# A four-layer transformer kernel: low latent rows beside the high ones, the root's bias, the last chunk's turn and the first head's casts

## The chip, the cores and the metric

One core of one Trainium2 chip. The metric is device time in microseconds (us) of the whole program; before the change it is 725.24 us, the median of 3 runs (724.01 to 726.54).

## The reference, cut to what matters

Two layers over 1024 tokens of width 256, each an attention and a feed-forward part with a residual. Layer 0 has a linear attention with squared scores and a mixture of experts; layer 1 has a multi-head attention with low-rank latents (192 columns for the queries, 64 for keys and values) and a gated feed-forward part. What the change touches:

```python
# layer 0 attention: each head's 16 q and 16 k values are normalised
q = _layer_norm(x * gamma + beta)            # rsqrt(var + 1e-5), so a root with a bias
x = x + attention0(...)                      # then a layer norm of x for the router and the experts
# layer 1 attention, H = 16 heads, DN = 128, DR = 64, Q_RANK = 192, KV_RANK = 64
q_latent, kv_latent = x @ wq_down, x @ wkv_down
q_c = (q_latent @ wq_nope).reshape(b, t, H, DN)
q_r = apply_rope((q_latent @ wq_rope).reshape(b, t, H, DR))
k_c = (kv_latent @ wk_nope).reshape(b, t, H, DN)
k_r = apply_rope((kv_latent @ wk_rope).reshape(b, t, H, DR))
scores = einsum('bthd,bshd->bhts', [q_c, q_r], [k_c, k_r]) / sqrt(192)   # causal, softmax
out = einsum('bhts,bshd->bthd', softmax(scores), kv_latent @ wv_up) @ wo
```

## The kernel before, in words

Every engine has its own program, written out by hand; they meet at counting semaphores (`wait_ge`, `then_inc`). Products need near-fp32 precision, so each operand is split into a high fp32r part and a low rest, and `mm3` (L150) makes three matmuls of each product: high by high, high by low, low by high. PSUM is one tensor `PS` of eight banks of 512 columns.

**Layer 0, start.** For each of 8 token tiles PE makes q and k (one bank, `qk_bank`, banks 2 to 7) and v (banks 0, 1), L1613 to L1628. ACT squares q and k (L1371), DVE sums the squares (L1477) and adds the constant eps (L1479), ACT takes the root of two tiles at a time (L1377, L1378), DVE takes the reciprocal (L1482) and multiplies q and k by it into `YX` (L1485). POOL wraps each tile (L424) and makes key features (L419, 128x1920). Then PE turns tile 0 (`l0_turn`, L1631), ACT copies the turned rows (`act_turned`, L1379), and a loop over chunks c runs scores, state, turns and features (L1633 to L1655). The state of chunk 0 (L349) writes a ring bank that waits for all eight tiles of `YX` (`l0_z` 8, L286).

**Layer 0, end.** After the loop PE has two pairs of the next layer norm's transposes (`ln_pe`, L209), then the last chunk's turn and output product (`l0_wo_turn`, `l0_wo`), then the other two pairs. DVE has three pairs of normalisations (L199), one low part (L223), then `dve_x1` (L492, with the statistics of the last pair), the last normalisation and three low parts. The router's logits follow.

**Layer 1, latents.** PE makes the latents, turned, in four banks: bank row block m = 0 holds query rows 0 to 127, m = 1 holds query rows 128 to 191 in partitions 0 to 63 (QROWS) and the 64 key-value rows in partitions 64 to 127 (KVROWS). ACT casts the high parts `LTH` and copies `LTF`; DVE makes the low parts `LTL` (L657). With contraction tiles kt = 0, 1 a product over the 192 query rows takes 6 matmuls of 512 columns a bank.

**Layer 1, unrotated part.** Eight products q = 0 to 7 (`l1_unrotated`), each of two banks, 12 matmuls; POOL splits the weights of each (`un_split`, L685, L687) after the product before it; ACT drains the even ones (L715), DVE the odd ones (L717) into `QT`. Between them ACT and DVE split the rotary weights (L647, L648, L662, L664), with product 1 drained before and product 3 after them on DVE.

**Layer 1, projection and rotation.** For each of 8 token tiles PE makes queries (12 matmuls) and keys (6), `l1_project`; DVE multiplies them by the rotary table into `TQ` and `TK` (L746, L749), which have one buffer each; POOL adds the halves into `QTOK`, `KTOK` (L758); PE turns them (`l1_transpose`, L771), ACT copies them out (L782, L788). PE's order is: project tile t, turn tile t - 1. The last tile's key sum is DVE's (L1552).

**First head.** ACT, DVE and POOL then split the first head's queries and keys (`QH`, `QL`, `KH`, `KL`) and POOL splits `KVHL`; PE begins the first scores (`a_scores`) after all of it. Two query tiles' scores use banks 0, 1 and 2, 3. A loop over 16 heads follows, then the output projection and the feed-forward part, which the change leaves alone.

## Time and profile before

| | |
|---|---|
| timed runs | 724.01, 725.24, 726.54 us |
| profiled execution | 723.73 us, its span 722.0 us |
| busy | PE 669.3 us (93%), DVE 498.6, ACT 409.0, POOL 344.2 |
| mean granted TensorE clock | 0.969 |
| chain that ended last, by engine | PE 81%, DVE 9%, ACT 4%, issue 3%, POOL 1%, DMA 1% |

All times of single instructions are of the profiled execution, in us from the start of its span. In a row of a timeline the first number is the start, the second the time to the end of the (merged) instructions, "x" their count, and in brackets the idle time before and what ended it. A matmul's end is modelled, and neighbours overlap: the distance between two starts is what one costs in a row of them. PEclk 1.00 is 2.4 GHz, 0.50 is 1.2 GHz.

### The profile page before, as it was taken

Reading aid. Unit: us, or ns where it says so; the run is one execution under the profiler, and the core shown is the slowest. Engines: PE = TensorE matmul, PEld = TensorE weight load, DVE = VectorE, ACT = ScalarE, POOL = GpSimd, SP = SyncE. Lnnn points to the kernel's source line nnn. Section 1 sums busy time; section 2 is a strip of 40 time slices with the busy share of each in tenths; the row PEclk is TensorE's granted clock in tenths of the full one; section 3 lists DMA queues with packets and bytes.
Section 4 is the critical chain, followed back from the end, with each engine's and each line's share of the span. In section 5 each row is a group of like instructions: output and inputs, shape, how many; then the busy total and the mean of one; then the engine's idle time right before and its main releaser. Section 6 shows DMA issues by size and latency. Waiting matters only on the chain.

```text
span 722.0 us, 14347 instructions
## 1 busy us (share of the span) xinstructions
PE 669.3 (93%) x4838; PEld 580.7 (80%) x4838; DVE 498.6 (69%) x918; ACT 409.0 (57%) x847; POOL 344.2 (48%) x334
## 2 busy tenths in 40 slices
PE   3979998699999998899959999999999999998998
PEld 3658887488999987678848889988898899887887
DVE  3485773499788872458766878878888878836563
ACT  5335554465666623425567777777777777721440
POOL 5246644334344340338855365748475665634210
PEclk9788999999999999999979999999999999999999
DMA  4006000691000000000000000000000000310001
GB/s 163 1 20 275 2 3 2 201 224 58 0 0 0 0 2 0 1 0 1 1 0 1 16 16 31 15 15 15 15 15 15 29 7 22 123 40 1 1 7 52
DMA packets 9674, 25.08 MB, mean 35 GB/s; under 512 B 3424, under 2 KB 7136, under 8 KB 8928
## 3 DMA queue, kind: packets, MB, share of 16 engines
q1 hardware_dynamic: 9632, 24.51, 10.8%
q8 instruction: 27, 0.44, 0.3%
q14 instruction: 15, 0.12, 0.1%
HBM read 23.40 MB, written 1.11 MB: 34 GB/s over the span
## 4 chain that ended last, share of the span: by engine, by line
PE 81%; DVE 9%; ACT 4%; issue 3%; POOL 1%; DMA 1%; SPq 0%; DVEq 0%; ACTq 0%; POOLq 0%
PE PS L153 11%; PE PS L154 10%; PE PS L155 10%; PE PS L863 9%; PE PS L850 6%; PE PS L845 6%; PE PS L846 5%; PE PS L876 5%; PE PS L874 5%; PE PS L597 2%; PE PS L304 2%; PE PS L771 2%; PE PS L849 1%; PE PS L209 1%; PE PS L317 1%
## 5 line engine op out<-in xcount | busy, mean ns | idle before, releaser
L888 DVE TENSOR_TENSOR PTL<-PS,PTH 128x512 fp32r<-128x512 f32 x192 | 100.3, 551 | 24.1 <-ACT PTH L883 24.0
L933 DVE TENSOR_REDUCE RT<-PS 128x1 f32<-128x1024 f32 (+7 forms) x128 | 96.5, 754 | 21.6 <-PE PS L850 19.5
L927 ACT ACTIVATE P<-PS,RT 128x1024 f32<-128x1024 f32 (+7 forms) x128 | 95.5, 751 | 18.4 <-DVE RT L933 17.5
L883 ACT CAST PTH<-PS 128x512 fp32r<-128x512 f32 x192 | 83.9, 484 | 32.8 <-PE PS L863 32.7
L845 PE MATMUL PS<-KH,QH 128*128 128x512 f32 x192 | 73.3, 382 | 7.0 <-DVE KL L1560 6.0
L863 PE MATMUL PS<-IDF,P 128*128 128x128 f32 x576 | 76.7, 273 | 0.1
L850 PE MATMUL PS<-KH,QL 128*128 128x512 f32 x192 | 72.4, 377 | 0.0
L863 PEld LDWEIGHTS PS<-IDF,P 128*128 128x128 f32 x576 | 65.7, 140 | 5.2 <-ACT P L927 0.4
L846 PE MATMUL PS<-KL,QH 128*128 128x512 f32 x192 | 67.3, 350 | 0.0
L874 PE MATMUL PS<-PTH,KVHL 128*128 128x512 f32 x192 | 66.4, 350 | 0.9 <-DVE QT L946 0.5
L570 DVE SCALAR_TENSOR_TENSOR X<-PS,CMB,X 128x256 f32<-128x256 f32 x160 | 65.4, 476 | 0.0
L876 PE MATMUL PS<-PTL,KVHL 128*128 128x512 f32 x192 | 63.4, 347 | 0.0
L907 POOL CAST QH<-QT 128x1024 fp32r (+1 forms) x15 | 15.6, 1040 | 78.3 <-PE PS L850 72.5
L153 PE MATMUL PS<-DNH,AH 128*128 128x256 f32 x160 | 46.4, 290 | 2.6 <-DVE X L570 2.1
L845 PEld LDWEIGHTS PS<-KH,QH 128*128 128x128 f32 x192 | 36.9, 192 | 14.1 <-issue 6.3
L154 PE MATMUL PS<-DNL,AH 128*128 128x256 f32 x160 | 45.2, 283 | 0.0
L155 PE MATMUL PS<-DNH,AL 128*128 128x256 f32 x160 | 45.2, 282 | 0.0
L549 ACT ACTIVATE RELU<-PS 128x512 f32<-128x512 f32 x40 | 23.6, 590 | 36.6 <-PE PS L155 36.6
L850 PEld LDWEIGHTS PS<-KH,QL 128*128 128x128 f32 x192 | 36.8, 192 | 4.2
L874 PEld LDWEIGHTS PS<-PTH,KVHL 128*128 128x128 f32 x192 | 36.3, 189 | 4.5 <-DVE PTL L888 1.1
L560 DVE TENSOR_TENSOR AL<-RELU,AH 128x512 fp32r<-128x512 f32 x40 | 27.4, 691 | 17.6 <-ACT RELU L555 17.6
L846 PEld LDWEIGHTS PS<-KL,QH 128*128 128x128 f32 x192 | 37.1, 193 | 3.1
(269 smaller groups left out, 1845.9 us busy)
## 6 DMA issues: line engine op xcount, KB each, us to landing
RLB<-sums SPq DMA_DIRECT2D x16, 256.0 KB, 3.3
WO<-in_wo SPq DMA_DIRECT2D x1, 3072.0 KB, 29.3
UP<-in_up SPq DMA_DIRECT2D x1, 2560.0 KB, 9.7
DOWN<-in_down SPq DMA_DIRECT2D x1, 2560.0 KB, 15.4
WQN<-in_wqn SPq DMA_DIRECT2D x1, 1536.0 KB, 6.4
...
```

The source lines that it names most:

```text
L153: nc.tensor.matmul(o, lh, rh, start=start, stop=False)
L154: nc.tensor.matmul(o, lh, rl, start=False, stop=False)
L155: return nc.tensor.matmul(o, ll, rh, start=False, stop=stop)
L845: nc.tensor.matmul(o, QH[:, p, tile(tt)], KH[:, p, n0:n1], start=True, stop=False)
L846: nc.tensor.matmul(o, QH[:, p, tile(tt)], KL[:, p, n0:n1], start=False, stop=False)
L850: last = nc.tensor.matmul(o, QL[:, p, tile(tt)], KH[:, p, n0:n1], start=False, stop=True)
L863: last = nc.tensor.transpose(PS[:, PT_BANKS + n % 3, tile(tt % HIGH)], p_rows(tt)[:, tile(sb)], IDF[:, :])
L874: nc.tensor.matmul(PS[:, O_BANK, cols], KVHL[:, sb, :], PTH[:, n % 4, cols], start=(sb == 0), stop=False, skip_group_check=True)
L876: nc.tensor.matmul(PS[:, O_BANK, cols], KVHL[:, sb, :], PTL[:, n % 4, cols], start=False, stop=(n in (NT - 1, GROUPS - 1)), skip_group_che ...
L888: nc.vector.tensor_tensor(PTL[:, n % 4, cols], pt_bank(n), f(PTH[:, n % 4, cols]), ALU.subtract)\
L927: nc.scalar.activation(p_rows(tt)[:, 0:(tt + 1) * P], s_view(i), ACT.Exp, bias=NM[:, c:c + 1], accum_out=LS[:, c:c + 1]).then_inc(sem("a_p ...
L933: nc.vector.tensor_reduce(NM[:, c:c + 1], s_view(i), axis=AX.X, op=ALU.max, negate=True).then_inc(sem("a_m"), 1)
```

## The change

- Root: the constant is no longer added by DVE; it is the bias operand of ACT's root. Tile 0's turn moves on PE from behind the eight tiles to behind tile 5, and its copies on ACT behind the root of tiles 4 and 5.
- Layer 0, end: the last chunk's turn and product stand ahead of the layer norm's transposes; DVE's `dve_x1` ahead of the third normalisation.
- Latents: the second contraction tile holds the query rows' high part and, in the partitions that the key-value rows had, their low part; the key-value rows stand likewise in `LTL`. Weights are doubled in the other 64 partitions. A query product takes 5 matmuls for 6, a key product 2 for 3. ACT has one more half-height cast for each of two column blocks, DVE one more subtraction for each, ACT two more copies of the weight products, DVE three subtractions for two and two memsets for the rotary weights; POOL has one memset less.
- Last tile's turn: groups go to banks 4, 2, 5, 3 for 0, 1, 2, 3 and start when the tile before is wholly drained; ACT drains groups 0 and 2, casts the first head's last columns, then drains groups 1 and 3. PE waits for those at the second query tile's scores only.
- First head: POOL casts the two pieces of `KH` that ACT cast, ahead of its `KVHL` split.

```diff
...
@@ -611,7 +611,8 @@
-                nc.scalar.copy(WRN[0:QR - P, 1, cols], PS[0:QR - P, 2 + half, :]).then_inc(sem("wn"), 1)
+                for rows in (QROWS, KVROWS):
+                    nc.scalar.copy(WRN[rows, 1, cols], PS[QROWS, 2 + half, :]).then_inc(sem("wn"), 1)
@@ -641,7 +642,10 @@
-                    nc.scalar.copy(LTH[:, m, cols], PS[:, 4 + 2 * m + n, :]).then_inc(sem("lth"), 1)
+                        for part, rows in ((LTH, QROWS), (LTL, KVROWS)):
+                            nc.scalar.copy(part[rows, 1, cols], PS[rows, 6 + n, :]).then_inc(sem("lth"), 1)
+                    else:
+                        nc.scalar.copy(LTH[:, 0, cols], PS[:, 4 + n, :]).then_inc(sem("lth"), 1)
         def l1_rotary_hi(act):
@@ -651,38 +655,44 @@
         def l1_latents_dve(dve):
             for n in range(2):
-                for m in range(2):
-                    dve.wait_ge(sem("lth"), 2 * n + m + 1)
-                    cols = slice(512 * n, 512 * n + 512)
-                    nc.vector.tensor_tensor(LTL[:, m, cols], PS[:, 4 + 2 * m + n, :], f(LTH[:, m, cols]), ALU.subtract)\
-                        .then_inc(sem("ltl"), 1)
+                cols = slice(512 * n, 512 * n + 512)
+                dve.wait_ge(sem("lth"), 3 * n + 1)
+                nc.vector.tensor_tensor(LTL[:, 0, cols], PS[:, 4 + n, :], f(LTH[:, 0, cols]), ALU.subtract)\
+                    .then_inc(sem("ltl"), 1)
+                dve.wait_ge(sem("lth"), 3 * n + 3)
+                nc.vector.tensor_tensor(LTH[KVROWS, 1, cols], PS[QROWS, 6 + n, :], f(LTH[QROWS, 1, cols]), ALU.subtract)\
+                    .then_inc(sem("ltl"), 1)
+                nc.vector.tensor_tensor(LTL[QROWS, 1, cols], PS[KVROWS, 6 + n, :], f(LTL[KVROWS, 1, cols]), ALU.subtract)\
+                    .then_inc(sem("ltl"), 1)
         def l1_rotary_lo(dve):
-            nc.vector.tensor_tensor(WRNL[:, :, 0:H1 * DR], WRN[:, :, 0:H1 * DR], f(WRH1[:]), ALU.subtract)\
-                .then_inc(sem("rw_lo"), 1)
-            nc.vector.tensor_tensor(WKRL[:], WKR[:], f(WKRH[:]), ALU.subtract).then_inc(sem("rw_lo"), 1)
+            for kt, rows in ((0, slice(0, P)), (1, QROWS)):
+                nc.vector.tensor_tensor(WRNL[rows, kt, 0:H1 * DR], WRN[rows, kt, 0:H1 * DR], f(WRH1[rows, kt]),
+                                        ALU.subtract).then_inc(sem("rw_lo"), 1)
+            nc.vector.tensor_tensor(WKRL[KVROWS], WKR[KVROWS], f(WKRH[KVROWS]), ALU.subtract).then_inc(sem("rw_lo"), 1)
+            nc.vector.memset(f(WRNL[KVROWS, 1, 0:H1 * DR]), 0.0).then_inc(sem("rw_lo"), 1)
+            nc.vector.memset(f(WKRL[QROWS]), 0.0).then_inc(sem("rw_lo"), 1)
         def l1_kv(pe):
-            pe.wait_ge(sem("ltl"), 4)
+            pe.wait_ge(sem("ltl"), 6)
         def un_split(pool, q):
-            pool.wait_ge(sem("wn"), 4)
+            pool.wait_ge(sem("wn"), 6)
-                nc.gpsimd.memset(f(UNH[:, :, 1]), 0.0).then_inc(sem("un_0"), 1)
-                pool.wait_ge(sem("un_0"), 2)
+                pool.wait_ge(sem("un_0"), 1)
-                nc.gpsimd.tensor_copy(UNH[rows, q % 2, kt], src[rows, kt]).then_inc(sem("un_hi"), 1)
+                nc.gpsimd.tensor_copy(UNH[:, q % 2, kt], src[:, kt]).then_inc(sem("un_hi"), 1)
@@ -696,14 +706,14 @@
-                pe.wait_ge(sem("un_0"), 2)
+                pe.wait_ge(sem("un_0"), 1)
             for n in range(2):
-                for kt in range(2):
-                    last = mm3(un_banks(q)[:, n, :], (UNH[:, q % 2, kt], UNL[:, q % 2, kt]),
-                               (LTH[:, kt, cols], LTL[:, kt, cols]), start=(kt == 0), stop=(kt == 1))
+                mm3(un_banks(q)[:, n, :], (UNH[:, q % 2, 0], UNL[:, q % 2, 0]), (LTH[:, 0, cols], LTL[:, 0, cols]), stop=False)
+                nc.tensor.matmul(un_banks(q)[:, n, :], UNH[:, q % 2, 1], LTH[:, 1, cols], start=False, stop=False)
+                last = nc.tensor.matmul(un_banks(q)[:, n, :], UNL[:, q % 2, 1], LTH[:, 1, cols], start=False, stop=True)
         def l1_unrotated_out(eng, q):
@@ -722,15 +732,17 @@
-                for kt in range(2):
-                    last = mm3(PS[:, 4 + b, :], (LTH[:, kt, tile(tt)], LTL[:, kt, tile(tt)]),
-                               (WRH1[:, kt, cols], WRNL[:, kt, cols]), start=(kt == 0), stop=(kt == 1))
+                mm3(PS[:, 4 + b, :], (LTH[:, 0, tile(tt)], LTL[:, 0, tile(tt)]), (WRH1[:, 0, cols], WRNL[:, 0, cols]),
+                    stop=False)
+                nc.tensor.matmul(PS[:, 4 + b, :], LTH[:, 1, tile(tt)], WRH1[:, 1, cols], start=False, stop=False)
+                last = nc.tensor.matmul(PS[:, 4 + b, :], LTH[:, 1, tile(tt)], WRNL[:, 1, cols], start=False, stop=True)
-                last = mm3(PS[:, 6 + b, :], (LTH[:, 1, tile(tt)], LTL[:, 1, tile(tt)]), (WKRH[:, cols], WKRL[:, cols]))
+                nc.tensor.matmul(PS[:, 6 + b, :], LTL[:, 1, tile(tt)], WKRH[:, cols], start=True, stop=False)
+                last = nc.tensor.matmul(PS[:, 6 + b, :], LTL[:, 1, tile(tt)], WKRL[:, cols], start=False, stop=True)
         def l1_rotate(dve, tt):
@@ -758,22 +770,28 @@
+        def turn_bank(tt, g):
+            return (4, 2, 5, 3)[g] if tt == NT - 1 else g
         def l1_transpose(pe, tt):
-                if tt:
+                if tt == NT - 1:
+                    pe.wait_ge(sem("qk_t"), 4 * tt)
+                elif tt:
-                    last = nc.tensor.transpose(PS[:, g, i * P:(i + 1) * P], src[:, tt % 2, col:col + P], IDF[:, :])
+                    last = nc.tensor.transpose(PS[:, turn_bank(tt, g), tile(i)], src[:, tt % 2, col:col + P], IDF[:, :])
-        def l1_transposed(act, tt):
-            for g in range(4):
-                src = PS[:, g, :].rearrange("p (q t) -> p q t", q=4)
+        def l1_transposed(act, tt, groups=range(4)):
+            for g in groups:
+                src = PS[:, turn_bank(tt, g), :].rearrange("p (q t) -> p q t", q=4)
@@ -827,6 +845,8 @@
         def a_scores(pe, h, p, i):
+            if i == 1 and isinstance(h, int) and h == 0:
+                pe.wait_ge(sem("qk_t"), 4 * NT)
@@ -1321,11 +1341,19 @@
+            pool.wait_ge(sem("q_sum"), NT)
+            pool.wait_ge(sem("k_sum"), NT - 1)
+            pool.wait_ge(sem("q_tr"), 2 * NT - 2)
+            nc.gpsimd.tensor_copy(KH[KVROWS, 0, :], f(LTL[KVROWS, 1, :])).then_inc(sem("k_hi0"), 1)
+            pool.wait_ge(sem("k_hi0"), 1)
+            pool.wait_ge(sem("qk_t"), 4 * (NT - 1))
+            nc.gpsimd.tensor_copy(KH[0:DR, 0, SOFAR], KT[0:DR, 0, SOFAR]).then_inc(sem("k_hi0"), 1)
+            pool.wait_ge(sem("k_hi0"), 2)
-            pool.wait_ge(sem("k_hi"), 2)
+            pool.wait_ge(sem("k_hi"), 1)
@@ -1374,9 +1402,14 @@
-                nc.scalar.activation(SD[:, r, 0:H0], VS[:, r, 0:H0], ACT.Sqrt, scale=1.0).then_inc(sem("l0_sd"), 1)
-                nc.scalar.activation(SD[:, r, H0:], VS[:, r, H0:], ACT.Sqrt, scale=1.0 / D0).then_inc(sem("l0_sd"), 1)
-            act_turned(act, 0)
+                if j == 0:
+                    act.wait_ge(sem("ld_cst"), 16)
+                nc.scalar.activation(SD[:, r, 0:H0], VS[:, r, 0:H0], ACT.Sqrt, bias=CST[:, 80:81], scale=1.0)\
+                    .then_inc(sem("l0_sd"), 1)
+                nc.scalar.activation(SD[:, r, H0:], VS[:, r, H0:], ACT.Sqrt, bias=CST[:, 81:82], scale=1.0 / D0)\
+                    .then_inc(sem("l0_sd"), 1)
+                if j == 2:
+                    act_turned(act, 0)
...
@@ -1410,19 +1442,16 @@
-            act.wait_ge(sem("q_tr"), 2 * NT - 2)
-            nc.scalar.copy(KH[KVROWS, 0, :], f(LTH[KVROWS, 1, :])).then_inc(sem("k_hi"), 1)
-            nc.scalar.copy(KH[0:DR, 0, SOFAR], KT[0:DR, 0, SOFAR]).then_inc(sem("a_hi0"), 1)
-            l1_transposed(act, NT - 1)
-            act.wait_ge(sem("qk_t"), 4 * NT)
+            l1_transposed(act, NT - 1, (0, 2))
+            act.wait_ge(sem("qk_t"), 4 * NT - 2)
-            nc.scalar.copy(KH[0:KVR, 1, :], f(LTH[KVROWS, 1, :])).then_inc(sem("k_hi"), 1)
-            act.wait_ge(sem("k_hi"), 2)
+            l1_transposed(act, NT - 1, (1, 3))
+            act.wait_ge(sem("q_tr"), 2 * NT)
+            nc.scalar.copy(KH[0:KVR, 1, :], f(LTL[KVROWS, 1, :])).then_inc(sem("k_hi"), 1)
             def one(h, p, first=False, final=False):
@@ -1474,9 +1503,7 @@
-                    nc.vector.reduce_sum(VS[:, tt], SQ[:, tt % 2], axis=AX.X).then_inc(sem("l0_vr0"), 1)
-                    dve.wait_ge(sem("l0_vr0"), tt + 1)
-                    nc.vector.tensor_tensor(VS[:, tt], VS[:, tt], CST[:, 80:112], ALU.add).then_inc(sem("l0_vs"), 1)
+                    nc.vector.reduce_sum(VS[:, tt], SQ[:, tt % 2], axis=AX.X).then_inc(sem("l0_vs"), 1)
@@ -1501,13 +1528,15 @@
-            for j in range(3):
-                ln_dve_norm(dve, 1, j)
+            ln_dve_norm(dve, 1, 0)
+            ln_dve_norm(dve, 1, 1)
+            dve_x1(dve, NT - 1)
-            dve_x1(dve, NT - 1)
+            ln_dve_norm(dve, 1, 2)
+            ln_dve_lo(dve, 1, LN1_BANKS, 1)
-            for j in range(1, 4):
-                ln_dve_lo(dve, 1, LN1_BANKS, j)
+            ln_dve_lo(dve, 1, LN1_BANKS, 2)
+            ln_dve_lo(dve, 1, LN1_BANKS, 3)
@@ -1551,16 +1580,21 @@
-            nc.vector.tensor_copy(KL[KVROWS, 0, :], f(LTL[KVROWS, 1, :])).then_inc(sem("k_lo"), 1)
-            for cols, hi, lo in ((SOFAR, "a_hi0", "a_lo0"), (tile(NT - 1), "a_hi", "a_lo")):
-                dve.wait_ge(sem(hi), 2)
-                nc.vector.tensor_tensor(QL[:, 0, cols], QT[:, 0, cols], f(QH[:, 0, cols]), ALU.subtract)\
-                    .then_inc(sem(lo), 1)
-                nc.vector.tensor_tensor(KL[0:DR, 0, cols], KT[0:DR, 0, cols], f(KH[0:DR, 0, cols]), ALU.subtract)\
-                    .then_inc(sem(lo), 1)
+            nc.vector.tensor_copy(KL[KVROWS, 0, :], f(LTL[QROWS, 1, :])).then_inc(sem("k_lo"), 1)
+            dve.wait_ge(sem("a_hi0"), 1)
+            nc.vector.tensor_tensor(QL[:, 0, SOFAR], QT[:, 0, SOFAR], f(QH[:, 0, SOFAR]), ALU.subtract)\
+                .then_inc(sem("a_lo0"), 1)
+            dve.wait_ge(sem("k_hi0"), 2)
+            nc.vector.tensor_tensor(KL[0:DR, 0, SOFAR], KT[0:DR, 0, SOFAR], f(KH[0:DR, 0, SOFAR]), ALU.subtract)\
+                .then_inc(sem("a_lo0"), 1)
+            last = tile(NT - 1)
+            dve.wait_ge(sem("a_hi"), 2)
+            nc.vector.tensor_tensor(QL[:, 0, last], QT[:, 0, last], f(QH[:, 0, last]), ALU.subtract).then_inc(sem("a_lo"), 1)
+            nc.vector.tensor_tensor(KL[0:DR, 0, last], KT[0:DR, 0, last], f(KH[0:DR, 0, last]), ALU.subtract)\
+                .then_inc(sem("a_lo"), 1)
-            nc.vector.tensor_copy(KL[0:KVR, 1, :], f(LTL[KVROWS, 1, :])).then_inc(sem("k_lo"), 1)
+            nc.vector.tensor_copy(KL[0:KVR, 1, :], f(LTL[QROWS, 1, :])).then_inc(sem("k_lo"), 1)
             def one(h, p, first=False, final=False):
@@ -1626,10 +1660,11 @@
-            pe.wait_ge(sem("ones"), 4)
-            l0_turn(pe, 0, 0)
-            l0_turn(pe, 0, 1)
+                if tt == 5:
+                    pe.wait_ge(sem("ones"), 4)
+                    l0_turn(pe, 0, 0)
+                    l0_turn(pe, 0, 1)
@@ -1653,10 +1688,10 @@
+            l0_wo_turn(pe, NT - 1)
+            l0_wo(pe, NT - 1)
-            l0_wo_turn(pe, NT - 1)
-            l0_wo(pe, NT - 1)
...
@@ -1707,8 +1742,7 @@
-            pe.wait_ge(sem("k_hi"), 1)
-            pe.wait_ge(sem("qk_t"), 4 * NT)
+            pe.wait_ge(sem("k_hi0"), 2)
             def one(h, p, first=False, final=False):
...
@@ -1801,10 +1835,10 @@
-    wqr[0], wqr[1, :QR - P] = q[:P], q[P:]
+    wqr[0], wqr[1, :QR - P], wqr[1, QR - P:] = q[:P], q[P:], q[P:]
-    wkr[P - KVR:] = i["L1_attn_wk_rope"].reshape(KVR, H1, DR)[:, :, order]
+    wkr[:KVR] = wkr[P - KVR:] = i["L1_attn_wk_rope"].reshape(KVR, H1, DR)[:, :, order]
```

## Rows read from the trace of the kernel before

**Rows 1.** Windows: stretch, its length, PE busy (instructions), clock, DMA share, GB/s.
```profile
51.40:61.20 9.80, 8.90 (x96) 0.57 0.81 324
61.20:126.00 64.80, 60.52 (x1137) 1.00 0.09 35
317.70:361.40 43.70, 42.38 (x236) 1.00 0.00 1
```
**Rows 2.** Timelines of POOL, DVE and PE at the start of layer 0.
```profile
32.57 3.67 POOL L419 TENSOR_TENSOR FK<-YX 128x1920 f32<-128x1920 f32 x1
...
32.78 3.51 DVE L1479 TENSOR_TENSOR VS<-VS,CST 128x32 f32<-128x32 f32 x1
...
45.32 1.03 PE L296 MATMUL PS<-IDF,YX 128*128 128x128 f32 x8
...
49.13 0.68 DVE L1477 TENSOR_REDUCE VS<-SQ 128x32 f32<-128x512 f32 x1
...
51.03 1.22 DVE L1485 TENSOR_TENSOR YX<-PS,SD 128x480 f32<-128x480 f32 x2
...
53.44 1.83 PE L349 MATMUL PS<-FK,VA 128*32 128x120 f32 x32
```
**Rows 3.** Timelines of PE and DVE at the end of layer 0's attention.
```profile
130.33 1.13 PE L380 MATMUL PS<-WO,OT 128*128 128x256 f32 x4 [0.73 <-ACT OT L412]
...
132.50 0.30 DVE L178 BATCH_NORM_AGGREGATE MV<-STAT 128x2 f32<-128x6 f32 x2
133.89 0.78 DVE L199 TENSOR_SCALAR XN<-X,MV,RSTD 128x256 f32<-128x256 f32 x2 [1.09 <-POOL RSTD L188]
134.59 1.28 DVE L223 TENSOR_TENSOR XTL<-PS,XTH 128x512 fp32r<-128x512 f32 x2
...
135.42 1.08 PE L209 MATMUL PS<-IDF,XN 128*128 128x128 f32 x4 [3.52 <-DVE XTL L223]
```
**Rows 4.** Timelines of ACT and PE where the latents end.
```profile
290.40 0.59 ACT L644 CAST LTH<-PS 128x512 fp32r<-128x512 f32 x1
...
291.76 0.62 PE L153 MATMUL PS<-LTH,UNH 128*128 128x512 f32 x1 [2.01 <-DVE LTL L657]
```
**Rows 5.** Timelines of POOL and DVE in the unrotated part.
```profile
302.86 1.22 POOL L685 CAST UNH<-WRN 128x128 fp32r<-128x128 f32 x1 [1.89 <-PE PS L155]
...
305.45 2.47 DVE L717 TENSOR_SCALAR QT<-PS 64x1024 f32<-64x1024 f32 x2 [0.29 <-PE PS L155]
```
**Rows 6.** Chain that ended last, start and length, in the projection.
```profile
339.29 1.75 PE PS L771 x16
341.04 0.23 PE PS L153
```
**Rows 7.** Timelines of DVE, PE and POOL in the projection.
```profile
337.96 1.23 DVE L746 TENSOR_TENSOR TQ<-PS,ROPE 128x1024 f32<-128x1024 f32 x1 [1.10 <-PE PS L155]
...
340.00 1.04 PE L771 MATMUL PS<-IDF,KTOK 128*128 128x128 f32 x8
...
342.82 2.41 POOL L758 TENSOR_TENSOR KTOK<-TK 128x1024 f32<-128x1024 f32 x1
...
343.84 1.22 DVE L746 TENSOR_TENSOR TQ<-PS,ROPE 128x1024 f32<-128x1024 f32 x1 [1.13 <-PE PS L155]
```
**Rows 8.** Timelines of POOL, DVE and PE before the first head's scores.
```profile
366.21 1.68 POOL L1325 CAST KVHL<-KV 128x512 fp32r<-128x512 f32 x1
367.97 1.59 POOL L1327 TENSOR_TENSOR KVHL<-KV,KVHL 128x512 fp32r<-128x512 f32 x1
...
367.45 0.99 DVE L1554 CAST KL<-LTL 64x1024 fp32r<-64x1024 f32 x1
...
374.50 0.69 DVE L1563 CAST KL<-LTL 64x1024 fp32r<-64x1024 f32 x1
...
374.62 0.77 PE L845 MATMUL PS<-KH,QH 128*128 128x512 f32 x1 [6.05 <-DVE KL L1560]
...
379.10 1.03 POOL L911 CAST KH<-KT 64x1024 fp32r<-64x1024 f32 x1 [0.17 <-POOL QL L909]
```

13 lines of the change are left out of this document (6 added, 7 removed).

## The prediction

> **What bounds the kernel now.** I read the chain that ended last first: it is PE for 81% of the span. So a matmul removed counts where PE is the limit, and the gaps of PE count everywhere. Then I read windows by stage for the places that the change touches, and the timelines of all engines there. The reader is to see five places. At the start of layer 0 PE has done its eight tiles and two turns by about 46.4 and stands idle until tile 0's turned rows are copied; the state of chunk 0 follows at 53.44 [rows 2]. PE then works at a mean clock of 0.57 up to 61.2, and at 1.00 after it [rows 1]. At the end of layer 0 it waits 3.52 us for the last normalisation [rows 3], at the end of the latents 2.01 us for a low part [rows 4]. In the projection it is busy 42.38 of 43.70 us at full clock [rows 1], so it is the limit there. Ahead of the first head it waits 6.05 us [rows 8]. The experts (136 to 259) and the heads (375 to 627) are not edited; their work follows PE's, so I let them shift whole.
>
> **Root, and tile 0's turn.** DVE's addition of the constant to 32 columns took 3.51 us where POOL's FK product ran from 32.57 to 36.24 [rows 2]: it ended only with it. Two of the eight additions are of that kind, but most of that time is cover: PE, at 2.96 us a tile, ends tile 7 no sooner for it. What counts is the tail. From the start of the last sum (49.13) to the end of the last YX (51.03 + 1.22 = 52.25) it is 3.1 us, 0.2 of it the addition [rows 2]. After: PE ends tile 7 at 45.5 + 1.0 = 46.5, since tile 0's turn (1.03 us, [rows 2]) now stands before tiles 6 and 7; the square takes 0.6, so the last sum starts at 47.2 and YX ends at 47.2 + 2.9 = 50.1. The state waits for exactly that and starts at 50.1 instead of 53.5 [rows 2]: **3.4 us**. Scores of chunk 0 need only tiles 4 and 5 of YX and the copies on ACT, both there by 46.4, and are off the path. The moved copies stand on ACT ahead of the squares of tile 6; they start at about 41.3 and take 1.1, while tile 6 ends at 43.4: no cost. If DVE's sums or reciprocals wait for POOL's second FK product (up to about 43.4) the last sum is still not touched.
> The clock: PE's gap becomes 50.1 - 47.5 = 2.6 us instead of 5. On the path from the state to chunk 1's features there are about 7 us of PE work at 1.2 GHz; they could be 2.5 us shorter, or not at all. I take the middle, **1.2 us**, between 0 and 2.5.
>
> **End of layer 0.** The last output product follows the first pair of transposes: it starts at 128.1 + 0.65 = 128.75 instead of 130.33, so the statistics end at 132.80 - 1.58 = 131.2 [rows 3]. DVE then has a low part, a normalisation, another low part and the last normalisation, at 0.64 and about 0.68 each [rows 3]: 131.2 + 2.6 = 133.8, and the last transposes start at 133.95 instead of 135.42: **1.5 us**. POOL's root (1.1 us after the statistics) is ready by then; the load of layer 1's weights on SP, released by the same sum, starts 1.6 us sooner, and nothing needs it for 100 us. The clock fell in this 3.52 us gap; now no gap is over 2 us. The six logit matmuls at half clock cost 1.2 us more than at full clock; I take a third, **0.4 us**, between 0 and 1.2.
>
> **Latents and the unrotated part.** Behind the last latent ACT has one cast more (0.6), DVE one subtraction more (0.64, the price of a 128x512 one in [rows 3]): PE starts 1.25 us later than 291.76 [rows 4]. The extra copies of the weight products end well before POOL needs them. A product loses 2 of 12 matmuls at 0.23 us [rows 6], 0.46, and eight of them 3.7 us. But its drain by DVE takes 2.47 us [rows 5], and the next odd product may start only after it: 2.47 + 2.28 + 0.1 for two products is 4.85 us, against 4.56 of PE, so the second half is bound by DVE. In front of it DVE has three subtractions, together as long as the two before, and two memsets of 1024 columns. No memset of DVE is in the trace; the nearest row is the cast of 64x1024, 0.69 us [rows 8], and the far one the subtraction of as many, 1.2: I take 0.6 each started back to back, 1.2 in all, for it is a one-input operation. So product 3 is drained 1.2 us later than its matmuls allow. POOL's split of product 4's weights meets DVE's subtractions as before, when a cast of 0.29 took 1.22 us [rows 5]. Worked through, product 7 ends 0 to 1.4 us sooner, by how long PE stays at half clock behind its longer gap; I take **0.8 us**.
>
> **Projection.** A tile loses 4 of 18 matmuls, 0.91 us: PE would need 5.88 - 0.91 = 4.97 us a tile (18 matmuls of 0.23 and 1.75 of turns, [rows 6]; rotations start at 337.96 and 343.84, [rows 7]). That is not what it gets. Follow one tile: its rotation starts at 337.96, POOL's key sum ends at 342.82 + 2.41 = 345.23, 7.27 us later [rows 7]. Now the keys may be turned (0.1 for the handoff). From the start of that turn to the next rotation are 3.84 us (340.00 to 343.84, [rows 7]), less the two query matmuls that fall away, 0.46: 3.38, and 0.1 since PE stood idle. PE turns tile t between projecting t + 1 and t + 2, so this circle of 7.27 + 0.1 + 3.38 + 0.1 = 10.85 us serves two tiles: **5.43 us a tile** instead of 5.88. The single buffer TQ gives a bound of 5.0 and DVE one of 4.7, so they are slack. The first rotation gains 0.2, the first distance 0.6 (5.57 to 5.0), the other six 0.45 each, 2.7; in sum **3.4 us**, against 6.2 if PE were the limit.
>
> **Last turn and first head.** Late next are DVE and POOL. POOL's first cast started at 366.21 beside DVE's key sum and took 1.68 us, ending 0.45 after that sum; DVE's next cast, 0.69 by itself, took 0.99 [rows 8]. So they take turns, and of two waiting the other engine comes next. After: from the sum's end at +1.2 (from POOL's start of casting, before 366.21) POOL has 0.9 (KH, by 1.03 less what overlaps, [rows 8]), 0.85, 0.5, 1.15, DVE 0.55, 1.0, 1.0, 0.2, 0.2, all with two SBUF inputs or a one-input cast in SBUF: in sum 6.35. PE needs both ends, since it still waits for KVHL. Scores start at 1.2 + 6.35 + 0.1 = 7.65 after that point; before, at 374.62 - 366.21 = 8.41: **0.8 us**. ACT's path, shorter by three casts and two drains, is ready some 2 us before. Waiting for the whole of the tile before costs the last turn nothing visible: ACT's drain and POOL's sum end together. If DVE and POOL did not exclude each other, scores would start at about 4.4: 4.0 us. That is the other end. The second query tile's scores wait for groups 1 and 3, drained 2 us before.
> The Trainium skill (GPSIMD Engine Reference, section 8, Key points) says that POOL shares its SBUF interfaces with VectorE and contends with instructions that have two SBUF inputs or run in a 2-port mode; section 4.1 of it advises VectorE for elementwise work. By that rule all nine steps exclude each other, which gives the 0.8 and not the 4.0; the trace agrees at 366.21 and at 32.57.
>
> **Sum.** 3.4 + 1.2 + 1.5 + 0.4 + 0.8 + 3.4 + 0.8 = 11.5 us. The profiled execution of 723.73 us becomes 712.2; it lies 1.5 under the median of the runs, 725.24, so the median becomes **713.7 us**, 1.6% less. All bounds low: 3.4 + 1.5 + 0 + 2.7 + 0 = 7.6, 717.6 us.
>
> **Rivals.** (1) Every matmul removed pays, because PE's order hides the circle: 2.4 for 0.8 in the unrotated part, 6.1 for 3.4 in the projection: 709.4. For it: PE is at 97% there; against it: the circle's rows. (2) POOL and DVE overlap more than I say: 4.0 for 0.8, 710.5. Against it: 3.51 us for a 32-column addition. (3) Both: 706.2. (4) The clock gives nothing and a longer low stretch eats the unrotated part's gain: 1.2, 0.4 and 0.8 fall away, 716.1. For it: PE restarts after gaps of 2.6 and 3.3 us. (5) It ends slower: PE, no longer the limit of the projection, waits 0.5 us in every 5.43 and the granted clock falls to 1.2 GHz there. Then a tile takes 14 x 0.46 + 3.5, some 9.9 us instead of 5.4; over 8 tiles that is 36 us more, 749. It decides at three tiles (4.5 us each against 11.5). Against it: from 61.2 to 126 PE was busy 93% at clock 1.00 [rows 1], and here it would be 91%.
>
> **How the numbers follow.** Forecast 0.46, (1) 0.15, (2) 0.12, (3) 0.05, (4) 0.17, (5) 0.05, of which 0.01 with two or three low tiles and no net change. The range 708 to 718 holds the forecast, (1), (2) and (4), with 0.3 beyond the low bounds' sum; about 0.85. This kernel's measurement can tell about 0.3% (2.2 us) from no change. Faster 0.95, same 0.01, slower 0.04.
>
> **What would show it.** State of chunk 0 at 50; windows behind it with a clock over 0.57. Last transposes of layer 0 some 1.5 us closer to the attention loop's end. PE's gap before the first unrotated product 3.3 us instead of 2.0. In the projection rotations 5.0 and 5.8 us apart in turn, mean 5.43, with PE waiting for KTOK each second tile; 4.97 would show (1). Before the first head POOL's casts of KH and KVHL stretched, and scores 7.65 us after POOL starts; 4.4 shows (2). The prediction is wrong if the experts or the heads change their pace, which no row of before suggests.

## The result, and the profile after

The changed kernel took 718.9 us in the median of four runs (716.6 to 719.3), the kernel before 725.9 beside it (724.0 to 726.5): a ratio of 0.990, with a 95% interval from 0.987 to 0.993. That is 6.9 us less, where 11.5 were forecast, and 0.9 us above the upper end of the range. The profiled run took 718.9 us, with a span of 717.2 us, a mean granted clock of 0.967 and 14,253 instructions (14,347 before). So the direction was right and the size too large by 4 to 5 us. Most of the forecast's mechanisms are in the profile nearly to the tenth. Where the rest went takes some care to see.

Read the changed kernel's stages in the order of the prediction. First the start of layer 0, timelines of DVE and PE (start, length, what it does, idle time before it and what ended that):

```profile
49.49 0.69 DVE L1506 TENSOR_REDUCE VS<-SQ 128x32 f32<-128x512 f32 x1 [2.26 <-ACT SQ L1399]
50.78 0.55 DVE L1509 RECIPROCAL SD<-SD 128x64 f32<-128x64 f32 x1 [0.60 <-ACT SD L1409]
51.36 1.22 DVE L1512 TENSOR_TENSOR YX<-PS,SD 128x480 f32<-128x480 f32 x2
...
52.64 1.83 PE L349 MATMUL PS<-FK,VA 128*32 128x120 f32 x32 [2.71 <-DVE YX L1512]
```

The state starts 3.15 us after the last sum, against 4.31 before [rows 2], and PE's gap is 2.71 us (2.6 forecast). But the last sum itself starts at 49.49, later than before (49.13) instead of 2 us sooner, so this stage gained only 0.8 us of the 3.4.

The end of layer 0's attention, DVE and PE:

```profile
130.48 0.72 DVE L199 TENSOR_SCALAR XN<-X,MV,RSTD 128x256 f32<-128x256 f32 x2
131.12 0.68 DVE L223 TENSOR_TENSOR XTL<-PS,XTH 128x512 fp32r<-128x512 f32 x1
131.72 1.20 DVE L199 TENSOR_SCALAR XN<-X,MV,RSTD 128x256 f32<-128x256 f32 x2
...
132.97 0.66 PE L209 MATMUL PS<-IDF,XN 128*128 128x128 f32 x4 [1.06 <-DVE XN L199]
```

The four steps of DVE stand in the new order, and the last turn follows the last normalisation at 132.97 (135.42 before, [rows 3]). The largest gap of PE is 2.17 us, before the turn ahead of it, where none over 2 us was forecast. From chunk 1's output to this turn the kernel takes 72.91 us, 1.4 less than before (74.29).

The latents' end and the unrotated part, PE and DVE:

```profile
291.06 0.80 PE L153 MATMUL PS<-LTH,UNH 128*128 128x512 f32 x1 [3.33 <-DVE LTL L665]
...
300.00 2.45 DVE L671 TENSOR_TENSOR WRNL<-WRN,WRH 128x1024 fp32r<-128x1024 f32 x2 [0.23 <-ACT WKRH L652]
302.48 1.37 DVE L673 TENSOR_TENSOR WKRL<-WKR,WKRH 64x1024 fp32r<-64x1024 f32 x1
304.02 0.91 DVE L674 MEMSET WRNL<- 64x1024 f32 x1 [0.16 <-issue]
305.20 0.91 DVE L675 MEMSET WKRL<- 64x1024 f32 x1 [0.27 <-issue]
306.14 2.48 DVE L727 TENSOR_SCALAR QT<-PS 64x1024 f32<-64x1024 f32 x2
311.35 2.48 DVE L727 TENSOR_SCALAR QT<-PS 64x1024 f32<-64x1024 f32 x2 [2.73 <-PE PS L716]
...
313.97 0.47 PE L153 MATMUL PS<-LTH,UNH 128*128 128x512 f32 x1 [0.39 <-DVE QT L727]
...
316.55 2.48 DVE L727 TENSOR_SCALAR QT<-PS 64x1024 f32<-64x1024 f32 x2 [2.73 <-PE PS L716]
```

PE's gap grew from 2.01 us [rows 4] to 3.33, by the 1.25 of the forecast and 0.07. A memset of 64x1024 takes 0.91 us and the next step starts 1.18 or 0.94 us after it; the two stand for 2.1 us ahead of product 3's drain, where I had 1.2. The drains of the odd products are 5.21 us apart (4.85 forecast), with DVE waiting for PE and PE for DVE in turn: product 7 starts at 313.97, when DVE has drained product 5 out of the same two banks, and its own drain starts at 316.55, when its matmuls are done.

The projection, POOL's sums and PE's turns, and the rotations on DVE:

```profile
334.66 2.38 POOL L770 TENSOR_TENSOR KTOK<-TK 128x1024 f32<-128x1024 f32 x1
...
337.10 1.09 PE L789 MATMUL PS<-IDF,KTOK 128*128 128x128 f32 x8 [0.39 <-POOL KTOK L770]
...
342.25 1.09 PE L789 MATMUL PS<-IDF,KTOK 128*128 128x128 f32 x8
...
334.95 1.23 DVE L758 TENSOR_TENSOR TQ<-PS,ROPE 128x1024 f32<-128x1024 f32 x1 [0.41 <-PE PS L738]
...
340.53 1.22 DVE L758 TENSOR_TENSOR TQ<-PS,ROPE 128x1024 f32<-128x1024 f32 x1 [0.83 <-PE PS L738]
...
345.69 1.22 DVE L758 TENSOR_TENSOR TQ<-PS,ROPE 128x1024 f32<-128x1024 f32 x1 [0.42 <-PE PS L738]
```

Rotations are 5.58 and 5.16 us apart in turn, and PE waits for KTOK in each second tile: the circle of two tiles, 10.74 us of the 10.85 worked out. From the first to the last rotation it is 37.62 us, against 40.73.

Before the first head, DVE, POOL and PE:

```profile
362.72 1.41 DVE L1583 CAST KL<-LTL 64x1024 fp32r<-64x1024 f32 x1
...
367.20 1.34 DVE L1593 TENSOR_TENSOR QL<-QT,QH 128x128 fp32r<-128x128 f32 x1
368.47 0.28 DVE L1594 TENSOR_TENSOR KL<-KT,KH 64x128 fp32r<-64x128 f32 x1
...
361.65 1.93 POOL L1347 CAST KH<-LTL 64x1024 fp32r<-64x1024 f32 x1
363.65 1.27 POOL L1350 CAST KH<-KT 64x896 fp32r<-64x896 f32 x1
364.98 1.35 POOL L1353 CAST KVHL<-KV 128x512 fp32r<-128x512 f32 x1
366.42 1.98 POOL L1355 TENSOR_TENSOR KVHL<-KV,KVHL 128x512 fp32r<-128x512 f32 x1
...
368.89 0.76 PE L865 MATMUL PS<-KH,QH 128*128 128x512 f32 x1 [4.18 <-DVE KL L1594]
```

POOL and DVE take turns step by step: POOL's cast of 1.03 us [rows 8] takes 1.93 here, and DVE's subtraction of 128 columns takes 1.34 and ends with POOL's step. Scores start 7.24 us after POOL's first cast (7.65 forecast, 8.41 before the change, where that first cast was KVHL's).

### The profile page after: what moved, and what is told of

Its sections match the earlier page's. It is cut to its first block, busy times and chain, and to the rows that moved or that the text cites. A ratio compares the mean times of both kernels' runs of the same rounds, so it can differ in the third digit from the quotient of the medians.

```text
span 717.2 us, 14253 instructions
## 1 busy us (share of the span) xinstructions
PE 662.9 (92%) x4790; PEld 572.5 (80%) x4790; DVE 497.0 (69%) x915; ACT 410.5 (57%) x849; POOL 348.0 (49%) x335
## 4 chain that ended last, share of the span: by engine, by line
PE 77%; DVE 11%; POOL 4%; ACT 3%; issue 3%; DMA 1%; DVEq 0%; SPq 0%; ACTq 0%; POOLq 0%
PE PS L153 10%; PE PS L154 9%; PE PS L155 9%; PE PS L883 9%; PE PS L870 6%; PE PS L865 6%; PE PS L866 5%; PE PS L896 5%; PE PS L894 5%; PE PS L597 2%; PE PS L304 2%; POOL KTOK L770 1%; POOL QTOK L770 1%; PE PS L869 1%; PE PS L296 1%
## 5 line engine op out<-in xcount | busy, mean ns | idle before, releaser
L896 PEld LDWEIGHTS PS<-PTL,KVHL 128*128 128x128 f32 x192 | 36.2, 188 | 4.0
```

What stands on the lines that cost most here:

```text
L896: nc.tensor.matmul(PS[:, O_BANK, cols], KVHL[:, sb, :], PTL[:, n % 4, cols], start=False, stop=(n in (NT - 1, GROUPS - 1)), skip_group_che ...
```

## The experiments

**Where the loss at the start lies.** The windows of the first products for both kernels (stretch, length, busy time with instructions of PE, PEld, DVE, ACT and POOL, granted clock, DMA). Before:

```profile
21.00:26.00 5.00, 5.00 (x15) 3.60 (x14) 0.88 (x2) 0.86 (x2) 0.00 (x0) 0.52 0.00 0
26.00:31.00 5.00, 5.00 (x25) 3.54 (x25) 1.50 (x4) 2.75 (x6) 0.00 (x0) 1.00 0.00 0
```

After:

```profile
21.00:26.00 5.00, 5.00 (x15) 3.60 (x14) 0.69 (x1) 0.86 (x2) 0.00 (x0) 0.50 0.00 0
26.00:31.00 5.00, 5.00 (x15) 3.44 (x14) 0.69 (x1) 1.63 (x3) 0.00 (x0) 0.50 0.00 0
```

PE is busy throughout in both, with the same products. After, the granted clock stayed at 1.2 GHz five microseconds longer, and PE did 15 instructions there instead of 25: it is 2.5 us behind. Theory A says that this is chance, different from one execution of a kernel to the next; rival B that the change brought it. PE's program is the same in both kernels up to tile 5's product, which speaks for A. The changed kernel again, unedited:

> The changed kernel once more, unedited. In its first profile the granted clock stayed at 1.2 GHz until 31 us, in the profile of before until 26 us, though all instructions up to tile 5 of the root are the same. Theory A (where the clock rises at the start varies from execution to execution of one kernel): the rise of this profile lies elsewhere than at 31, the runs scatter by 2 us and more, and where it rises near 26 tile 0's turn is at about 39.5 instead of 41.9. Rival B (the change itself moved it): the rise is at 31 again, tile 0's turn at 41.9 again, and the runs lie within 0.5 us of 718.9. The forecast of 713.7 would need a stay until 26 and a clock that doesn't fall in the turn of layer 0's end.

It took 714.1 to 722.0 us in six runs, median 717.0. Its profile:

```profile
21.00:26.00 5.00, 5.00 (x25) 3.50 (x25) 0.69 (x1) 1.04 (x3) 0.00 (x0) 0.98 0.00 0
26.00:31.00 5.00, 5.00 (x24) 3.25 (x23) 3.05 (x5) 3.36 (x7) 0.97 (x3) 1.00 0.01 3
```

The clock rose at about 21 this time, and tile 0's turn started at 37.44 instead of 41.88. Theory A holds. The span was 717.7 us all the same, for the clock fell in other places, two of them costly: the first distance of the projection was 6.71 us instead of 5.14, and from chunk 1's output to the last turn of layer 0 it took 75.47 us instead of 72.91. (It fell at 304.5 as well, in the unrotated part, which took 0.17 us more.) The kernel before scatters as widely: 60 runs, those beside the experiments and the profiled one, took 720.3 (mean clock 0.978) to 729.3 us (0.960), median 724.4.

So I read the experiments in two ways. First by the lengths of stages in their profiles. Then by a fit through all 150 runs, one level for each kernel and one slope in common: the time falls by 0.49 us for each 0.001 of mean clock, and what is left scatters by 0.9 us. It gives each kernel's difference from the one before "at equal clock"; what an edit itself does to the clock is not in it, and a fit shows what goes together, not what causes it.

**The four parts alone.** The root part:

```
-                    nc.vector.tensor_tensor(VS[:, tt], VS[:, tt], CST[:, 80:112], ALU.add)
+                nc.scalar.activation(SD[:, r, 0:H0], VS[:, r, 0:H0], ACT.Sqrt, bias=CST[:, 80:81], scale=1.0)
+                if tt == 5:            # PE; ACT's copies of tile 0 stand before the squares of tile 6
+                    l0_turn(pe, 0, 0)
+                    l0_turn(pe, 0, 1)
```

> Only the root part: the constant as a bias of the square root, tile 0's turn and copies before tile 6. By the forecast 3.4 us for the tail (the state's first matmul 3.0 to 3.3 us after the last sum starts, against 4.3 before) and up to 1.2 us of clock: 720.5 to 722. If the change itself keeps the clock low until 31 us (rival B): about 0.8 us, 724.5 or more. Theory A: rise at the start anywhere from 26 to 31, and in either case the state starts 2.7 us behind tile 7's last matmul.

Median 718.5 us (716.2 to 725.0, twelve runs; ratio 0.992, 0.989 to 0.996), 2.4 us less at equal clock. Its profile has the clock at 1.2 GHz until 31, as the first one of after; the state starts 3.15 us after the last sum.

The low rows beside the high ones, without the other parts:

```
-                for kt in range(2):
-                    last = mm3(PS[:, 4 + b, :], (LTH[:, kt, tile(tt)], LTL[:, kt, tile(tt)]), ...
+                mm3(PS[:, 4 + b, :], (LTH[:, 0, tile(tt)], LTL[:, 0, tile(tt)]), ...
+                nc.tensor.matmul(PS[:, 4 + b, :], LTH[:, 1, tile(tt)], WRH1[:, 1, cols], ...
+                last = nc.tensor.matmul(PS[:, 4 + b, :], LTH[:, 1, tile(tt)], WRNL[:, 1, cols], ...
```

> Only the low rows beside the high ones: 2 of 12 matmuls less in a product, 4 of 18 in a tile of the projection, two memsets more on DVE. Forecast 0.8 in the unrotated part and 3.4 in the projection, 4.2 in all; by the first profile of after it was 0.9 lost by the clock behind the longer gap and by memsets of 0.91 (1.18 from start to start) against my 0.6, so 2.4 to 3.3 in all: 722. If every removed matmul paid: 8.5, 716.7. Rotations of the projection 5.37 us apart in the mean (circle) against 4.97 (PE the limit).

Median 722.6 us (718.9 to 725.9, twelve runs; ratio 0.995, 0.992 to 0.998), 3.8 less at equal clock. The rotations of the projection are 5.59 and 5.15 us apart in turn, after a first distance of 6.10 in which the clock fell. That every removed matmul pays is out.

The last turn and the first head's casts:

```
+            return (4, 2, 5, 3)[g] if tt == NT - 1 else g          # banks of the last turn
+            nc.gpsimd.tensor_copy(KH[KVROWS, 0, :], ...)           # POOL, before on ACT
+            nc.gpsimd.tensor_copy(KH[0:DR, 0, SOFAR], KT[0:DR, 0, SOFAR])
```

> Only the last tile's turn in banks of its own and the first head's casts in the new order, with POOL casting the first keys; the projection stays at 5.85 us a tile. Forecast 0.8 us: scores 7.65 us after POOL's first cast and 13 us behind the last rotation, against 13.2 before (361.41 to 374.62) and 12.2 in the first profile of after (356.68 to 368.89). If DVE and POOL did not exclude each other (a rival of the prediction) 4.0 us: scores 10 us behind the last rotation. The runs of one kernel scatter by 8 us with the clock, so the verdict is read from the marks of the profile, where the time itself should say 0 to 2 us.

Median 721.1 us (720.0 to 726.1, ten runs; ratio 0.998, 0.995 to 1.001), 1.4 less at equal clock. In its profile the last rotation is at 359.64 and the first scores at 371.86: 12.22 us, against 13.21 before. That POOL and DVE overlap (10 us) is out. The expected 13 us was too long by 0.8.

The end of layer 0:

```
+            l0_wo_turn(pe, NT - 1)
             ln_pe(pe, 1, LN1_BANKS, 0)
+            l0_wo(pe, NT - 1)
             ln_pe(pe, 1, LN1_BANKS, 1)
-            l0_wo_turn(pe, NT - 1)
-            l0_wo(pe, NT - 1)
```

> Only the end of layer 0: the last output product behind the first pair of turns, DVE's steps in the new order. Forecast 1.5 us plus 0.4 of clock, read from the start of DVE's last statistics to the start of the last turn on PE: 4.3 before (stats of the last pair end at 132.5, turn at 135.4), 2.8 here. Theory A: the sum of the four parts taken alone at equal clock is the gain of the whole, 6.9 to 7.7 us; root alone gave 2.5 and the packed rows 3.8 at equal clock, so 0.5 to 1.5 is left for this part and about as much for the head. Rival (a wait takes the place of the one removed: logits wait for POOL's split): nothing, 0.

Median 724.5 us (720.7 to 727.3, ten runs; ratio 0.999, 0.996 to 1.002), 0.9 less at equal clock. Its own profile doesn't help: the clock fell in the last part of layer 0's loop. The part's worth is read from profiles without such a fall: chunk 1's output to the last turn takes 74.3 us in three kernels with the old end and 72.8 to 73.0 in four with the new one. The reading that was named for this run misses: from the last pair's statistics to the last turn it is 3.94 us, where before it was 3.58 and not 4.3. The gain lies ahead of the statistics: the last output product starts 67.56 us after chunk 1's output in the changed kernel, 69.20 before, which is 1.6 us sooner, as forecast, and 0.4 of it is given back behind them.

At equal clock the four parts sum to 8.5 us; the whole, over both of its sets, gives 7.3 (each of the five uncertain by about 0.3). The difference of 1.2 is under twice its own uncertainty, so they may add. In one place they do not: the stretch from the last rotation to the first scores is 12.77 us in pack_only and 12.22 in head_only, but 12.21 with both parts, so 0.4 us of it is in both parts' worth.

**Is the start's clock PE's idle time?** In the profile of after PE is idle from 14.3 to 16.1 and from 17.3 to 18.4. The changed kernel with small matmuls there:

```
             ln_pe(pe, 0, LN_BANKS, 1)
+            for _ in range(8):
+                nc.tensor.matmul(PS[:, 5, 0:P], WQK[:, 0, tile(0)], BDG[:, :], start=True, stop=True)
             ln_pe(pe, 0, LN_BANKS, 2)
             ln_pe(pe, 0, LN_BANKS, 3)
+            for _ in range(6):             # the same matmul
```

> The changed kernel with 14 small matmuls more on the idle PE at the start (8 behind the second group of the first turns, 6 ahead of tile 0's product), into a bank that nobody uses yet; nothing waits for their result. They keep PE busy where it was idle from 14.3 to 16.1 and from 17.4 to 18.4. Theory A (what the start lost is only the clock): the clock doesn't fall before the first products, or falls later and rises sooner; at full clock from 18 on, tile 0's turn comes up to 6 us sooner (36 against 41.9) and the kernel takes 713 to 715. Rival B (the low stretch comes from the products themselves, or DVE and ACT limit the root): no gain, 719 to 720, tile 0's turn at 41 to 43.

Median 713.0 us (710.3 to 717.4, six runs; ratio 0.983, 0.978 to 0.988). Its first window:

```profile
18.00:21.00 3.00, 3.00 (x20) 2.45 (x19) 2.23 (x4) 0.92 (x3) 0.26 (x1) 1.00 0.00 0
```

The clock doesn't fall before the state (at 47.3 it does), and tile 0's turn starts at 36.94. So it is in all four profiles with the gaps filled, and in two of the nine without (head_only and keys_later); by chance alone such a split would come about one time in fifty. In the mean this kernel is 4.5 us below the changed one (six runs against ten). The same edit to the kernel before:

> The kernel before with the 14 small matmuls at the start. If the start's clock is a matter of PE's idle time there and not of the change, the kernel before gains as much as the changed one: no low stretch before the state of chunk 0, tile 0's turn at 42.9 to 43.0 us (45.3 to 47.6 in the profiles with a stay at 1.2 GHz), 2 to 4 us less than before in the median. If it gained nothing, the changed kernel's gain of 4 to 5 would come from the change.

Median 724.2 us (719.7 to 726.3, ten runs; ratio 0.997, 0.994 to 1.001): 1.5 us less in the mean, if anything, a miss of the 2 to 4. The start is as expected (clock 1.00 from 18 to 34, tile 0's turn, behind tile 7 in this kernel, at 42.81), but in its profile the clock fell twice near the end of layer 0, where that stretch took 78.08 us instead of 74.29. So time won at the start can be lost there. Whether the one brings the other is open: such a fall is in five of the eight profiles whose start is at full clock by 21 us, and in one of the other five.

The start at full clock gives the cleanest measure of the root part. With the clock at 1.00 from the first product on, the state starts 31.9 us after that product in head_only and warm_before, with the old root, and 28.6 in warm_start, keys_later and best, with the new one: 3.3 us. The last sum comes 27.5 and 25.4 us after that product, so 2.1 of the 3.3 lie ahead of it and 1.2 behind it.

**Do the memsets hold up the unrotated part?**

```
-            nc.vector.memset(f(WRNL[KVROWS, 1, 0:H1 * DR]), 0.0)      # in l1_rotary_lo
-            nc.vector.memset(f(WKRL[QROWS]), 0.0)
             l1_unrotated_out(dve, 3)
+            nc.vector.memset(f(WRNL[KVROWS, 1, 0:H1 * DR]), 0.0)
             l1_unrotated_out(dve, 5)
+            nc.vector.memset(f(WKRL[QROWS]), 0.0)
```

> The changed kernel with the two memsets of DVE moved behind the drains of the products 3 and 5, into DVE's idle time of 2.7 us each. If the memsets are what the forecast of the unrotated part missed, the drain of product 3 starts at 303.9 instead of 306.1 (2.1 us for two memsets, not my 1.2), the odd products follow 2.1 us sooner, and the first rotation gains 1.5 to 2.1 us. Rival (DVE is not the limit there; POOL's splits are): nothing. The gap between the first unrotated product and the first rotation was 28.0 us in the first profile of after; here 26.0 to 26.5 against 28.0.

Median 715.9 us (711.8 to 718.9, four runs; ratio 0.989, 0.984 to 0.995). DVE:

```profile
298.02 1.37 DVE L673 TENSOR_TENSOR WKRL<-WKR,WKRH 64x1024 fp32r<-64x1024 f32 x1
299.43 2.47 DVE L725 TENSOR_SCALAR QT<-PS 64x1024 f32<-64x1024 f32 x2
302.06 0.91 DVE L1573 MEMSET WRNL<- 64x1024 f32 x1 [0.16 <-issue]
304.99 2.48 DVE L725 TENSOR_SCALAR QT<-PS 64x1024 f32<-64x1024 f32 x2 [2.02 <-PE PS L714]
```

Product 3's drain follows the subtraction at once, the first memset lies in an idle stretch, and from the first unrotated product to the first rotation it is 26.15 us instead of 28.00: 1.85 us, what the two memsets cost in that place. (The drain of product 3 comes 2.26 us sooner behind that of product 1; the next distance is 5.56 us instead of 5.21 and takes 0.35 back.)

**Is the projection's limit the circle?**

```
+                l1_project(pe, tt, (0,))                # queries of tile tt
+                if tt >= 2:
+                    l1_transpose(pe, tt - 2, (2, 3))    # keys of tile tt - 2
+                l1_project(pe, tt, (1,))                # keys of tile tt
+                l1_transpose(pe, tt - 1, (0, 1))        # queries of tile tt - 1
```

> The changed kernel with another order of PE in the projection: queries of tile t projected, keys of tile t - 2 turned, keys of tile t projected, queries of tile t - 1 turned. The two-tile circle (rotation of t, POOL's key sum 7.3 us later, turn of the keys, next projection) then has three tiles' time. If the circle is what holds a tile at 5.37 us, a tile takes 5.0 to 5.1 us (PE 4.97, the buffer TQ 5.0), rotations evenly apart, 2.0 to 2.5 us less over seven tiles, some of it given back by one key turn more behind the last rotation. Rival (PE, DVE or the clock is the limit, and the waits for KTOK only hide it): 5.37 again.

Median 716.4 us (709.4 to 719.2, four runs; ratio 0.990, 0.984 to 0.996). The rotations on DVE:

```profile
327.24 1.23 DVE L760 TENSOR_TENSOR TQ<-PS,ROPE 128x1024 f32<-128x1024 f32 x1 [0.33 <-PE PS L739]
...
332.33 1.23 DVE L760 TENSOR_TENSOR TQ<-PS,ROPE 128x1024 f32<-128x1024 f32 x1 [0.34 <-PE PS L739]
...
337.41 1.23 DVE L760 TENSOR_TENSOR TQ<-PS,ROPE 128x1024 f32<-128x1024 f32 x1 [0.34 <-PE PS L739]
```

They are 5.08 us apart, evenly, and the part from the first to the last rotation takes 35.98 us instead of 37.62, 1.64 us less where 2.0 to 2.5 were expected. One edit to PE's order, with the same matmuls, takes the circle away; what is left is near the 5.0 that the prediction gave for the single buffer TQ and for PE's own work, and no run tells those two apart.

**All together.** The kernel called best has the filled start, the keys one tile later and the memsets between the drains, with WKRL's low part moved behind the drain of product 3 as well.

> The changed kernel with three edits together: the 14 small matmuls at the start, keys turned one tile later, and the two memsets and the key weights' low part (1.37 us of DVE) behind the drains of the products 3 and 5. Taken alone, by the marks: no low stretch at the start (up to 6 us where the clock would have stayed low until 31, nothing where it would have risen at 21), 1.6 us in the projection, 1.85 us and with the low part moved too 2.5 to 3.2 in the unrotated part. If they add: first unrotated product to first rotation 24.8 to 25.5 us (28.0 in after), rotations 5.08 apart, span about 704 to 707 and the runs' median 709. If DVE's steps between the drains now hold up POOL's splits, the unrotated part stays at 26.1.

Median 709.5 us (704.9 to 711.0, six runs; ratio 0.975, 0.970 to 0.980). First unrotated product to first rotation 23.91 us, better than the 24.8 to 25.5; no low stretch of the clock lies there in this profile, so part of it is the clock: the drain of product 1 comes 4.89 us after the first product, 6.23 in after. The projection takes 35.94 us.

> The kernel best with small matmuls in four more gaps of PE: 8 ahead of the first state, 5 ahead of the third group of the turns before the latents, 10 ahead of the first unrotated product, 10 ahead of the first scores; nobody waits for their results. If the low stretches behind those gaps come from PE standing idle in them, the profile shows fewer than the four that after_again and keys_later have at these places (behind the state's, the latents', the unrotated part's and the first head's start), each worth about 1.5 us: 1.5 to 5 us less than best. Rival: the fall comes however a gap is filled in part, or the small matmuls run at half clock (0.46 each instead of 0.23) and end later than the gap: 0 to 2 us slower than best.

Median 707.4 us (705.1 to 708.2, six runs; ratio 0.974, 0.970 to 0.978), the fastest kernel here, if only 1.2 us below best in the mean (2.1 in the median), where 1.5 to 5 were expected. Its window ahead of and in the first head:

```profile
360.00:366.00 6.00, 4.43 (x22) 3.68 (x23) 3.12 (x5) 2.29 (x4) 4.51 (x4) 1.00 0.01 3
```

In best, the stretch from 360 to 372 had 0.72:

```profile
360.00:372.00 12.00, 9.05 (x33) 7.22 (x34) 6.44 (x8) 5.00 (x9) 8.21 (x5) 0.72 0.00 1
```

From the first scores to the feed-forward it is 290.5 us instead of 292.2: this gap's filling pays 1.8 us in this profile. The eight matmuls ahead of the first state cost as much as they gave: the state starts 6.12 us after the last sum instead of 3.15, and chunk 1's output comes 11.83 us after the last sum, 11.58 in best. In the latents both kernels had the clock at 1.00, so the fillings there tell nothing.

## Why the prediction was wrong

Stage lengths of the profiles (us), each from the mark named to the next; the clock differs between them, as told above:

| Kernel | last sum to state | chunk 1 out to last turn of layer 0 | first latent to first unrotated product | on to first rotation | first to last rotation | last rotation to first scores |
|---|---|---|---|---|---|---|
| before | 4.31 | 74.29 | 8.71 | 28.92 | 40.73 | 13.21 |
| after | 3.15 | 72.91 | 10.64 | 28.00 | 37.62 | 12.21 |
| after_again | 3.15 | 75.47 | 10.61 | 28.17 | 38.94 | 12.21 |
| root_only | 3.15 | 74.29 | 8.56 | 28.90 | 40.77 | 13.21 |
| pack_only | 4.32 | 74.31 | 9.90 | 29.07 | 38.36 | 12.77 |
| head_only | 4.32 | 75.58 | 7.72 | 27.25 | 40.75 | 12.22 |
| keys_later | 3.14 | 72.97 | 9.04 | 27.98 | 35.98 | 12.21 |
| memset_between | 3.15 | 72.96 | 9.03 | 26.15 | 37.64 | 12.21 |

- **Root and tile 0's turn: right in size, not in its account.** 3.4 us forecast, 3.3 found at full clock. The prediction called DVE's long additions cover. Its own sum has the last sum start at 47.2 instead of 49.13, though, and says nothing of what had held it; the kernel before shows that, in rows of ACT and DVE:

```profile
42.04 3.31 DVE L1479 TENSOR_TENSOR VS<-VS,CST 128x32 f32<-128x32 f32 x1
...
46.20 0.23 ACT L1377 ACTIVATE SD<-VS 128x32 f32<-128x32 f32 x1 [5.74 <-DVE VS L1479]
...
47.19 0.61 ACT L1371 ACTIVATE SQ<-PS 128x512 f32<-128x512 f32 x1
```

  The second long addition held up the root of tiles 4 and 5, and the squares of tiles 6 and 7 stand behind that root on ACT. So the last sum started 3.65 us after PE's last product before, and 0.67 us after it in the changed kernel. PE lost nothing by the addition, as the prediction says, but the chain to the state did: those are the 2.1 us ahead of the last sum. No run takes the constant away without moving the turn, so this split is read from rows.
- **Its clock term: too large.** 1.2 us forecast. At full clock from the start, chunk 1's output comes 40.3 to 40.4 us after the first product with the old root and 36.2 to 37.0 with the new one, 3.8 less in the mean; 3.3 of it is the mechanism, so about 0.5 is the clock's.
- **End of layer 0: right.** 1.5 forecast, 1.4 found. Its clock term of 0.4 is not to be seen: from the last turn to the experts' first matmul it is 4.61 us before and 4.83 after. Where the clock stays up it is 3.46, but that was chance (memset_between and keys_later).
- **Latents and the unrotated part: this step failed.** Forecast a gain of 0.8; from the first latent to the first rotation it is 37.63 us before and 38.64 after, a loss of 1.0. Where the clock falls at least twice on the way, as in both these profiles, kernels with the old rows take 37.5 to 38.2 us and those with the new ones 38.6 to 39.0. PE's longer gap was priced rightly (9.04 against 7.72 us, 1.3, in the profiles without a long low stretch in the latents). Two terms were mis-sized, both on the path of DVE's drains. The first is the memsets': "I take 0.6 each started back to back, 1.2 in all", on the ground that it is a one-input operation like a cast. They hold up the drain of product 3 by 2.1 us, 0.9 more than that, and moved away they give back 1.85. The second is the pace behind them: two products were to take 4.85 us, with 0.1 for the handoffs, and take 5.21, twice, so 0.7 us more. That is the circle of product and drain in one pair of banks, with some 0.45 us of handoffs. It is not the clock's: the last two odd drains start 5.17 to 5.21 us apart in all eight profiles of kernels with the new rows. The clock has its share in the latents, which took 1.9 us longer up to the first unrotated product, 1.3 of it the gap and 0.6 matmuls at 1.2 GHz; the forecast had set aside as much for the clock, if behind the gap and not ahead of it (1.4, of which it took 0.8). About 0.2 us stays open. Rival 4 had the gain eaten up here, by the clock, but not turned into a loss.
- **Projection: right.** 3.4 forecast with its first rotation, 3.1 found from the first to the last, and 10.74 us for two tiles against 10.85. The rival in which each matmul pays is out, and keys_later shows why: it changes only the circle. Rival 5 was right in kind and small in size: in after_again and pack_only the clock did fall in the projection, but in its first tile alone, where PE waits 1.94 us for TQ; the first distance became 6.71 and 6.10 us instead of 5.14. Its threshold of three tiles was never near.
- **Last turn and first head: right.** 0.8 forecast, 1.0 found. The Trainium skill (GPSIMD Engine Reference, section 8, Key points) has POOL contend with VectorE's instructions of two SBUF inputs; the rows above agree and say how: each waits for the whole of the other's step.
- **Experts and heads kept their pace**, 142.6 to 143.2 us and, but for warm_all, 292.0 to 292.4. In the feed-forward the profile of after lost another 0.75 us (53.97 against 53.22) beside a longer low stretch; after_again did not.

Put together, with what was found: 3.3 + 0.5 + 1.4 + 0 - 1.0 + 3.1 + 1.0 = 8.3 us, against 11.5. Over both sets, ten runs, the changed kernel's mean is 717.9 us and that of the kernel before 724.9: 7.0 less, with 1.3 us between it and this sum, which the scatter of either mean covers in part. So 1.8 us of the error is the unrotated part's term, 1.1 the clock's two terms, 0.3 the small ones in sum, and the rest is that one execution's clock differs from the next by more than the terms that I weighed. That is also the fault of the range. It was built from bounds of the edits, 708 to 718, around a median of three runs that lay within 2.5 us, as if the clock's pattern of the profiled run belonged to the kernel. Runs of one kernel lie up to 9 us apart. What was argued and not shown: that no other small loss hides in the 1.3 us.
